# Attention product of an adaLN transformer layer in f32 instead of split f16: probabilities and values kept whole

## The chip, the cores and the metric

The kernel runs on one core of one Trainium2 chip. What counts is the device time of one execution in microseconds (us), here the median of three runs. A profile of one further execution goes with it.

## What is computed

One layer: modulated layernorm, attention with a sliding window and grouped heads, a projection, a residual, then a second modulated layernorm and a mixture of eight experts of which each token takes two. The change touches the attention alone. Cut to it:

```python
B, S, E = 2, 1024, 256        # tokens 2 x 1024, width 256
NQ, NKV, HD = 16, 4, 128      # 16 query heads share 4 key/value heads
WINDOW = 64
q, k, v = h @ Wq + bq, h @ Wk + bk, h @ Wv + bv      # q, k rotated (rope)
scores = where((j <= i) & (i - j <= WINDOW), q @ k.T / sqrt(HD), -inf)
weights = softmax(scores)
out = weights @ v
x = x + ga * (out @ Wo + bo)
```

## The kernel before, in words

Each engine's program is written out by hand. The 2048 tokens are four halves of 512; a half has 16 units (4 value heads by 4 tiles of 128 tokens), so there are 64 units. All engines walk over the same list of **slots** k = -10 to 81. In slot k the unit k is scored and its exponentials are taken, unit k-1 is transposed, unit k-2 meets the values (`attend`), and unit k-3 is projected. Beside that each slot has up to two **entries**: products of 128 x 512 that land in one of two PSUM banks called `ring` (queries "q", keys "k", values "v", transposes "ln" and "lt", router pieces "lg" and "rk"). The table `RING` says which entries a slot has; TensorE makes them in slot k, ScalarE and VectorE take them in slots k and k+1.

TensorE works in f16 with every operand split in a high and a low part: `three` multiplies high by high, high by low and low by high. So each operand is written twice: ScalarE writes the high half (`ACT.Copy`), VectorE the low half (the same value minus the high half).

What the change and the prediction speak of:

- **pT**, the transposed probabilities of a unit. TensorE transposes them into the bank `t_ps` (L644). ScalarE copies out the high half (L830), VectorE the low half (L1203), and the semaphore `s_pT_lo` lets TensorE go on with the next transpose and with `attend`, six matmuls of 256 columns (L514 to L516 with `o_ps<-pT,region`).
- **vals**, the values. A "v" entry is copied by ScalarE (L858) and VectorE (L1097), and SyncE's DMAs copy them, shifted by 64 partitions, into `valx`. Both lie in the big tile `region`.
- **neg_max** (L1187, VectorE) reads the scores; ScalarE's exponentials **exps** (L845) wait for it; **inv_sum** (L1220, VectorE) waits for them. **att** (L837 and L1211) takes `o_ps`, and `attend` of the next unit waits for the latter.
- The **weights of the experts** are split into `region` from slot 59 on (ScalarE L806, VectorE L1037). **rows_i** (L1178) are the row numbers by which GpSimd writes the routed tokens (L1364); for the third half they come in slot 63.

VectorE's order in a slot depends on the table:

```python
crowded = max(len(RING.get(k, ())), len(RING.get(k - 1, ()))) > 1
```

In a crowded slot it takes the entries, then neg_max, then pT's low half; otherwise pT's low half comes first, then neg_max. Of the 64 slots that have a pT copy (k = 2 to 65), 47 are crowded and 17 are not: 18, 34, 48 to 54, and 58 to 65. The slots of before can be counted in the trace by their neg_max: slot 28's starts at 240.14 us, slot 52's at 410.81 us.

Of the kernel before, what the change touches and what calls it, by code (L numbers as in the profile page):

```python
# [15 lines left out]
NQ, NKV, HD = 16, 4, 128  # L16
HG = NQ // NKV
# [3 lines left out]
P = 128  # L21
EC = E // P
TILES = S // P
ALL = B * TILES
TOKENS = B * S
HALF = TILES // 2
W_SCALE = 64.0
P_SCALE = 64.0
# [16 lines left out]
PER_HALF = NKV * HALF  # L45
UNITS = HALVES * PER_HALF
# [28 lines left out]
ORDER = [e for k in sorted(RING) for e in RING[k]]  # L75
ENTRIES = len(ORDER)
NTH = {e: n for n, e in enumerate(ORDER)}
VAL_AT = {e: n for n, e in enumerate(e for e in ORDER if e[0] == "v")}
ROPED = [e for e in ORDER if e[0] in "qk"]
SPLIT = [e for e in ORDER if e[0] in ("q", "k", "ln")]  # L80
NSPLIT = len(SPLIT)
# [36 lines left out]
def layer_kernel(nc, x, wq, bq, wk, bk, wv, bv, wo, bo, w_gate, w1, w3, w2, c_t, wmod,  # L118
                 cos_t, sin_t, mask_t, ident, ident16, identb, lower, tokens, bases, reverse, slot_nos, out):
    f32, f16, b16, i32, u32, u16 = (mybir.dt.float32, mybir.dt.float16, mybir.dt.bfloat16,  # L120
                                    mybir.dt.int32, mybir.dt.uint32, mybir.dt.uint16)
# [5 lines left out]
    with ExitStack() as ctx:  # L127
        def sb(name, shape, dt):
            return ctx.enter_context(nc.sbuf_tensor(name, shape, dt))

        def sem(name):
            return ctx.enter_context(nc.semaphore(name))
# [19 lines left out]


        vals_flat = carve(2 * TILES * NKV * HD)
        vals = vals_flat.rearrange("p (s t n) -> p s t n", s=2, t=TILES)
        valx_flat = carve(2 * TILES * NKV * HD)
        valx = valx_flat.rearrange("p (s t n) -> p s t n", s=2, t=TILES)
        cos_s = carve(2 * S).bitcast(f32)
        masks = carve(2 * 512).bitcast(b16).rearrange("p (a n) -> p a n", a=2)
        wq_f = valx_flat.bitcast(f32).rearrange("p (c n) -> p c n", c=EC)  # L160
# [6 lines left out]
        att = sb("att", [P, 2, 2, HG, P], f16)  # L167
        exps = sb("exps", [P, 2, 4, P], f32)
        probs = sb("probs", [P, 2, 4, P], f32)
        pT = sb("pT", [P, 2, 2, 512], f16)  # L170
        zrot = sb("zrot", [P, NZ, 512], f32)
        arot = sb("arot", [P, NA, 512], f32)
        sin_s = sb("sin_s", [P, S], f32)
# [131 lines left out]
        s_rotated_pool = sem("rotated_pool")  # L305
        s_split_hi = sem("split_hi")
        s_split_lo = sem("split_lo")
        s_val_hi = sem("val_hi")
        s_residual = sem("residual")
        s_scored = sem("scored")  # L310
        s_maxed = sem("maxed")
# [2 lines left out]
        s_normalized = sem("normalized")  # L314
        s_normalized_act = sem("normalized_act")
        s_probs_t = sem("probs_t")
        s_pT_hi = sem("pT_hi")
        s_pT_lo = sem("pT_lo")
        s_att_ps = sem("att_ps")
        s_att_hi = sem("att_hi")  # L320
        s_att_lo = sem("att_lo")
# [84 lines left out]
        def _(sp):  # L406
# [31 lines left out]
            for H in range(HALVES):  # L438


                sp.wait_ge(s_ring_freed, NTH[("v", H, 3)] + 1)
                lo, hi = H % 2 * HALF, (H % 2 + 1) * HALF
                first = lo or 1
                for s in range(2):
                    sp.dma_start(valx[0:64, s, lo:hi, :], vals[0:64, s, lo:hi, :]
                                 ).then_inc(s_vals_crossed[H % 2], 16)
                    sp.dma_start(valx[64:P, s, first:hi, :], vals[64:P, s, first - 1:hi - 1, :]
                                 ).then_inc(s_vals_crossed[H % 2], 16)

            sp.wait_ge(s_ring_filled, NTH[("q", UNITS - 1, 0)] + 1)  # L450

# [57 lines left out]
        def _(pe):  # L509
            mm = nc.tensor.matmul  # L510

            def three(out_ap, lhs, rhs, first, last):

                mm(out_ap, lhs(0), rhs(0), start=first, stop=False)  # L514
                mm(out_ap, lhs(0), rhs(1), start=False, stop=False)  # L515
                return mm(out_ap, lhs(1), rhs(0), start=False, stop=last)  # L516
# [119 lines left out]
            def transposed(k):  # L636
                pe.wait_ge(s_normalized, k + 1)
                pe.wait_ge(s_normalized_act, k + 1)
                if k == 0:
                    pe.wait_ge(s_wide_taken, 4)  # L640
                if k >= 1:
                    pe.wait_ge(s_pT_lo, k)
                for j in range(4):
                    last = nc.tensor.transpose(t_ps[:, j * P:(j + 1) * P], probs[:, k % 2, j, :], ident_f[:, :])  # L644
                last.then_inc(s_probs_t, 1)

            def attend(k):
                h, g, t = where(k)
                pe.wait_ge(s_pT_lo, k + 1)
                if k >= 1:  # L650
                    pe.wait_ge(s_att_lo, k)
                if k % PER_HALF == 0:
                    pe.wait_ge(s_vals_crossed[h % 2], (h // 2 + 1) * 64)
                o_v = o_ps[:, :].rearrange("p (h n) -> p h n", h=HG)
                for blk in range(2):
                    v = vals_of[blk]
                    last = three(o_v[:, :, blk * 64:(blk + 1) * 64],
                                 lambda s: v[:, s, t, g * HD:(g + 1) * HD],
                                 lambda s: pT[:, k % 2, s, blk * 256:(blk + 1) * 256].rearrange(
                                     "p (h n) -> p h n", h=HG), True, True)  # L660
                last.then_inc(s_att_ps, 1)

            def project(k):
# [103 lines left out]
        def _(act):  # L767
# [56 lines left out]
            for k in slot_list():  # L824
                if 0 <= k - 2 < UNITS:
                    u = k - 2
                    act.wait_ge(s_probs_t, u + 1)
                    if u >= 2:
                        act.wait_ge(s_att_ps, u - 1)
                    A(pT[:, u % 2, 0, :], t_ps[:, :], ACT.Copy, scale=P_SCALE).then_inc(s_pT_hi, 1)  # L830
                if 0 <= k - 3 < UNITS:
                    u = k - 3
                    g = u // HALF % NKV
# [14 lines left out]
                for e in RING.get(k, ()):  # L848
                    if e[0] in "qk":
                        swap(e)  # L850
                    elif e[0] == "v":
                        act.wait_ge(s_ring_filled, NTH[e] + 1)
                        if e[1] >= 2:

                            act.wait_ge(s_att_ps, PER_HALF * (e[1] - 1))
                            if e[1] % 2 == 0 and e[2] == 3:
                                act.wait_ge(s_att_ps, PER_HALF * (e[1] - 1) + 1)
                        A(vals[:, 0, e[1] % 2 * HALF + e[2], :], ring[NTH[e] % 2][:, :], ACT.Copy,  # L858
                          scale=1 / W_SCALE).then_inc(s_val_hi, 1)
                if 0 <= k < UNITS:  # L860
                    act.wait_ge(s_summed, k + 1)
                    if k >= 2:
# [101 lines left out]
        def _(dve):  # L964
# [116 lines left out]
            def take(e):  # L1081

                kind, i, j = e
                n = NTH[e]
                bank = ring[n % 2]
                if e in SPLIT_AT and SPLIT_AT[e] >= NA:
                    dve.wait_ge(s_split_lo, SPLIT_AT[e] - NA + 1)
                if kind in "kq":
                    col = bias_of(e)
                    half = (i if kind == "k" else i // PER_HALF) % 2  # L1090
                    dve.wait_ge(s_swapped, ROPED_AT[e] + 1)
                    last = S_(arot[:, SPLIT_AT[e] % NA, :], bank[:, :], bias_c[:, col:col + 1],  # L1092
                              cos_s[:, half * 512:(half + 1) * 512], ALU.add, ALU.mult)
                elif kind == "v":
                    dve.wait_ge(s_val_hi, VAL_AT[e] + 1)
                    t = i % 2 * HALF + j
                    last = S_(vals[:, 1, t, :], bank[:, :], 1 / W_SCALE, vals[:, 0, t, :],  # L1097
                              ALU.mult, ALU.subtract)
                else:
                    dve.wait_ge(s_ring_filled, n + 1)  # L1100
                    if kind == "ln":
                        last = V.tensor_scalar(arot[:, SPLIT_AT[e] % NA, :], bank[:, :],
                                               mod_c[:, 2 + j, i // 2:i // 2 + 1], mod_c[:, j, i // 2:i // 2 + 1],
                                               ALU.mult, ALU.add)
                    elif kind == "lt":
                        last = V.tensor_copy(h2T[:, j, :], bank[:, :])
                    elif kind == "lg":
                        last = V.tensor_copy(logit[:, :, :].rearrange("p t n -> p (t n)"), bank[:, 0:HALF * NX])
                    else:
                        link(V.tensor_tensor(place[:, :, :], bank[:, 0:HALF * NX].rearrange(  # L1110
                            "p (t n) -> p t n", n=NX), used_rows[:, :].unsqueeze(1).to_broadcast(G), ALU.add))
                        last = V.tensor_tensor(used_rows[:, :], bank[:, HALF * NX:(HALF + 1) * NX],
                                               used_rows[:, :], ALU.add)
                last.then_inc(s_ring_freed, 1)
# [75 lines left out]
            for k in slot_list():  # L1190
# [5 lines left out]
                if crowded:  # L1196
                    for e in RING.get(k - 1, ()):
                        take(e)
                    row_max(k)
                if 0 <= k - 2 < UNITS:  # L1200
                    u = k - 2
                    dve.wait_ge(s_pT_hi, u + 1)
                    S_(pT[:, u % 2, 1, :], t_ps[:, :], P_SCALE, pT[:, u % 2, 0, :], ALU.mult, ALU.subtract  # L1203
                       ).then_inc(s_pT_lo, 1)
                if not crowded:
                    row_max(k)
                if 0 <= k - 3 < UNITS:
# [131 lines left out]
        def _(pool):  # L1339
# [28 lines left out]
            for k in slot_list():  # L1368
# [20 lines left out]
                                        ).then_inc(s_turned, 1)  # L1389
                if k == -5:  # L1390
                    pool.wait_ge(s_wq_lo, 2 * EC)
                    Q.memset(valx[:, :, 0, :], 0.0).then_inc(s_pool_ready, 1)
                if k in NORM_AT:
                    rsqrt(NORM_AT[k])
                if 9 <= k % (2 * PER_HALF) < 9 + TILES and 0 <= k < UNITS:
# [100 lines left out]
```

## Time and profile before

| | us |
|---|---|
| median of 3 runs (770.37 to 771.95) | 771.56 |
| profiled execution, own time | 772.06 |
| its span in the trace | 770.2 |
| VectorE busy | 550.0 (71%) |
| TensorE busy | 585.1 (76%) |
| ScalarE busy | 483.8 (63%) |
| GpSimd busy | 380.5 (49%) |

The span runs from the first to the last instruction; the execution's own time has 1.86 us around it. Attention takes the stretch from about 55 to 492 us, the routing of the last half and the last splits that up to about 542 us, and the experts the rest. Busy shares are means over all of it.

### The profile page before, as it was taken

What the parts mean: (1) busy time and instruction counts of PE and PEld (TensorE: products, weight loads), DVE (VectorE), ACT (ScalarE), POOL (GpSimd) and SP (SyncE); (2) the same over time, 40 slices, a digit from 0 to 9 for tenths busy, and PEclk for the clock granted to TensorE, in tenths of its full rate; (3) what the DMA queues carried; (4) which work ended last, traced back from release to release, by engine and by line L of the source; (5) the groups of instructions that cost most, each with busy time, mean ns of one, the idle gap of its engine ahead of it and who ended that gap; (6) DMA issues with size and microseconds to landing.
All of it is one profiled execution on the core that took longest, in us unless ns stands there. A gap on an engine that the chain in (4) does not pass through costs nothing.

```text
span 770.2 us, 13835 instructions
## 1 busy us (share of the span) xinstructions
PE 585.1 (76%) x4211; PEld 394.0 (51%) x4245; DVE 550.0 (71%) x945; ACT 483.8 (63%) x1223; POOL 380.5 (49%) x336
## 2 busy tenths in 40 slices
PE   4945998899897878898777777520799999999900
PEld 3423665566674655675445565320466666666600
DVE  5687988889989999888989877998233333333346
ACT  3758899899897877898777787743133333333321
POOL 1476568776566668577587541574022222222224
PEclk9969999999999999999999998855799999999965
DMA  9710020000100000200000054653111111111163
GB/s 328 231 46 0 2 56 1 1 1 1 43 7 2 1 29 28 56 2 1 0 29 29 1 169 160 205 186 109 33 53 49 53 54 49 54 52 50 41 200 127
DMA packets 35063, 48.93 MB, mean 64 GB/s; under 512 B 5310, under 2 KB 26176, under 8 KB 34753
## 3 DMA queue, kind: packets, MB, share of 16 engines
q1 hardware_dynamic: 31600, 39.85, 16.6%
q0 software_dynamic: 3408, 8.41, 3.1%
q8 instruction: 28, 0.46, 0.3%
q14 instruction: 27, 0.21, 0.1%
HBM read 32.63 MB, written 12.60 MB: 59 GB/s over the span
## 4 chain that ended last, share of the span: by engine, by line
DVE 30%; PE 30%; ACT 18%; issue 11%; DMA 4%; POOL 3%; SPq 3%; POOLq 0%; ACTq 0%; DVEq 0%
ACT exps L845 10%; DVE q_s L1125 5%; PE score L514 3%; DVE neg_max L1187 3%; DVE arot L1092 3%; PE o_ps L514 3%; PE o_ps L515 2%; PE o_ps L516 2%; PE t_ps L729 2%; PE score L515 2%; PE y L514 2%; PE score L516 2%; PE y L515 2%; PE y L516 2%; POOL routed L1364 2%
## 5 line engine op out<-in xcount | busy, mean ns | idle before, releaser
L1388 POOL TENSOR_TENSOR zrot<-zrot,sin_s 128x512 f32<-128x512 f32 x80 | 112.5, 1415 | 33.1 <-ACT zrot L822 33.1
L845 ACT ACTIVATE exps<-score,neg_max 128x128 f32<-128x128 f32 x256 | 90.5, 367 | 59.5 <-DVE neg_max L1187 59.2
L1427 POOL DMA_INDIRECT results<-q_s,hT x39 | 38.4, 985 | 161.0 <-ACT q_s L930 161.0
L1374 POOL TENSOR_TENSOR arot<-arot,zrot 128x512 f32<-128x512 f32 x65 | 86.3, 1328 | 53.9 <-DVE arot L1092 52.7
L1379 POOL TENSOR_TENSOR probs<-exps,inv_sum 128x256 f32<-128x256 f32 x64 | 61.0, 953 | 85.4 <-DVE inv_sum L1220 85.3
L514 PE MATMUL ring<-hT,region 128*128 128x512 f16 x160 | 64.0, 400 | 50.1 <-DVE arot L1092 45.2
L676 PE MATMUL y<-region,att 128*128 128x256 f16 x768 | 97.2, 278 | 0.7 <-DVE att L1211 0.7
L924 ACT ACTIVATE q_s<-t_ps 128x512 f16<-128x512 f32 x39 | 23.3, 597 | 103.6 <-PE t_ps L729 103.6
L676 PEld LDWEIGHTS y<-region,att 128*128 128x128 f16 x768 | 76.5, 100 | 11.3 <-DVE att L1211 0.9
L1315 DVE SCALAR_TENSOR_TENSOR q_s<-y,q_s 128x512 f32<-128x512 f32 x39 | 27.0, 691 | 61.7 <-PE y L516 61.7
L1300 DVE TENSOR_TENSOR q_s<-t_ps,q_s 128x512 f16<-128x512 f32 x39 | 27.0, 692 | 60.7 <-ACT q_s L924 60.7
L1092 DVE SCALAR_TENSOR_TENSOR arot<-ring,bias_c,region 128x512 f32<-128x512 f32 x80 | 58.6, 743 | 9.2 <-ACT zrot L822 8.8
L516 PE MATMUL ring<-hT,region 128*128 128x512 f16 x160 | 64.4, 402 | 0.0
L515 PE MATMUL ring<-hT,region 128*128 128x512 f16 x160 | 64.0, 400 | 0.0
L1125 DVE TENSOR_TENSOR q_s<-arot,q_s 128x512 f16<-128x512 f32 x64 | 61.1, 957 | 0.0
L821 ACT ACTIVATE zrot<-ring,bias_c 64x512 f32<-64x512 f32 x80 | 54.8, 684 | 5.2 <-PE ring L516 3.1
L644 PE MATMUL t_ps<-ident_f,probs 128*128 128x128 f32 x256 | 40.7, 283 | 21.8 <-DVE pT L1203 21.5
L822 ACT ACTIVATE zrot<-ring,bias_c 64x512 f32<-64x512 f32 x80 | 54.5, 681 | 1.0
L845 ACT ACTIVATION_READ_ACCUMULATOR exps<-score,neg_max 128x1 f32 x256 | 52.5, 205 | 0.0
L514 PEld LDWEIGHTS ring<-hT,region 128*128 128x128 f16 x160 | 16.0, 100 | 70.2 <-DVE arot L1092 51.8
L644 PEld LDWEIGHTS t_ps<-ident_f,probs 128*128 128x128 f32 x256 | 30.0, 145 | 38.0 <-issue 32.8
L631 PE MATMUL score<-region,q_s 128*128 128x128 f16 x256 | 47.0, 221 | 2.4 <-DVE q_s L1125 0.6
(206 smaller groups left out, 1728.9 us busy)
## 6 DMA issues: line engine op xcount, KB each, us to landing
hT<-routed SPq DMA_DIRECT2D x39, 128.5 KB, 2.0
region<-results SPq DMA_DIRECT2D x16, 256.0 KB, 5.8
region<-region SPq DMA_DIRECT2D x12, 256.0 KB, 4.3
stage<-in_w SPq DMA_DIRECT2D x6, 512.0 KB, 5.5
hT<-in_w SPq DMA_DIRECT2D x6, 512.0 KB, 5.3
arot<-in_w SPq DMA_DIRECT2D x6, 512.0 KB, 4.0
q_s<-in_w SPq DMA_DIRECT2D x6, 512.0 KB, 5.2
x_s<-in_x SPq DMA_DIRECT2D x4, 512.0 KB, 7.1
```

Of the source, the lines that this page charges most:

```text
L514: mm(out_ap, lhs(0), rhs(0), start=first, stop=False)
L515: mm(out_ap, lhs(0), rhs(1), start=False, stop=False)
L516: return mm(out_ap, lhs(1), rhs(0), start=False, stop=last)
L644: last = nc.tensor.transpose(t_ps[:, j * P:(j + 1) * P], probs[:, k % 2, j, :], ident_f[:, :])
L676: last = mm(cols, att[:, k % 2, sa, n, :], wo_s[:, sw, g * HG + n, :], start=(g == 0 and n == 0 and i == 0 and u % 2 == 0), stop=(g == 3 a ...
L821: A(z[0:64], bank[64:P, :], ACT.Identity, bias=bias_c[64:P, col:col + 1])
L845: last = A(exps[:, k % 2, j, :], score[k % 2][:, j * P:(j + 1) * P], ACT.Exp, bias=neg_max[:, k % 2, j:j + 1], accum_out=row_sum[:, k % 2, ...
L1092: last = S_(arot[:, SPLIT_AT[e] % NA, :], bank[:, :], bias_c[:, col:col + 1], cos_s[:, half * 512:(half + 1) * 512], ALU.add, ALU.mult)
L1125: V.tensor_tensor(lo, src, hi, ALU.subtract).then_inc(s_split_lo, 1)
L1374: Q.tensor_tensor(a, a, zrot[:, r % NZ, :], ALU.add).then_inc(s_rotated_pool, 1)
L1379: Q.tensor_tensor(probs[:, k % 2, ACT_HEADS:], exps[:, k % 2, ACT_HEADS:], inv_sum[:, k % 2, ACT_HEADS:].unsqueeze(2).to_broadcast([P, 4 - ...
L1388: Q.tensor_tensor(z, z, sin_s[:, half * 512:(half + 1) * 512], ALU.mult).then_inc(s_turned, 1)
```

## The change

Values and probabilities stay f32 in one piece. `vals` and `valx` keep their bytes (two f16 halves become one f32). ScalarE alone copies pT out of PSUM, as f32; VectorE's low half is gone. VectorE alone writes the values, as f32; ScalarE's high half is gone. `attend` is two f32 matmuls of 256 columns in place of six f16 ones, and the values' shift takes two DMAs of twice the size in place of four.

```diff
-        vals = vals_flat.rearrange("p (s t n) -> p s t n", s=2, t=TILES)
+        vals = vals_flat.bitcast(f32).rearrange("p (t n) -> p t n", t=TILES)
-        valx = valx_flat.rearrange("p (s t n) -> p s t n", s=2, t=TILES)
+        valx = valx_flat.bitcast(f32).rearrange("p (t n) -> p t n", t=TILES)
-        pT = sb("pT", [P, 2, 2, 512], f16)
+        pT = sb("pT", [P, 2, 512], f32)
...
-                for s in range(2):
-                    sp.dma_start(valx[0:64, s, lo:hi, :], vals[0:64, s, lo:hi, :]
-                                 ).then_inc(s_vals_crossed[H % 2], 16)
-                    sp.dma_start(valx[64:P, s, first:hi, :], vals[64:P, s, first - 1:hi - 1, :]
-                                 ).then_inc(s_vals_crossed[H % 2], 16)
+                sp.dma_start(valx[0:64, lo:hi, :], vals[0:64, lo:hi, :]).then_inc(s_vals_crossed[H % 2], 16)
+                sp.dma_start(valx[64:P, first:hi, :], vals[64:P, first - 1:hi - 1, :]
+                             ).then_inc(s_vals_crossed[H % 2], 16)
...
             def transposed(k):
                 if k >= 1:
-                    pe.wait_ge(s_pT_lo, k)
+                    pe.wait_ge(s_pT_done, k)
...
             def attend(k):
-                pe.wait_ge(s_pT_lo, k + 1)
+                pe.wait_ge(s_pT_done, k + 1)
...
                 for blk in range(2):
-                    v = vals_of[blk]
-                    last = three(o_v[:, :, blk * 64:(blk + 1) * 64],
-                                 lambda s: v[:, s, t, g * HD:(g + 1) * HD],
-                                 lambda s: pT[:, k % 2, s, blk * 256:(blk + 1) * 256].rearrange(
-                                     "p (h n) -> p h n", h=HG), True, True)
+                    last = mm(o_v[:, :, blk * 64:(blk + 1) * 64], vals_of[blk][:, t, g * HD:(g + 1) * HD],
+                              pT[:, k % 2, blk * 256:(blk + 1) * 256].rearrange("p (h n) -> p h n", h=HG),
+                              start=True, stop=True)
...
-                    A(pT[:, u % 2, 0, :], t_ps[:, :], ACT.Copy, scale=P_SCALE).then_inc(s_pT_hi, 1)
+                    A(pT[:, u % 2, :], t_ps[:, :], ACT.Copy, scale=P_SCALE).then_inc(s_pT_done, 1)
...
-                        A(vals[:, 0, e[1] % 2 * HALF + e[2], :], ring[NTH[e] % 2][:, :], ACT.Copy,
-                          scale=1 / W_SCALE).then_inc(s_val_hi, 1)
...
-                    dve.wait_ge(s_val_hi, VAL_AT[e] + 1)
-                    t = i % 2 * HALF + j
-                    last = S_(vals[:, 1, t, :], bank[:, :], 1 / W_SCALE, vals[:, 0, t, :],
-                              ALU.mult, ALU.subtract)
+                    dve.wait_ge(s_ring_filled, n + 1)
...
+                    last = V.tensor_scalar(vals[:, i % 2 * HALF + j, :], bank[:, :], 1 / W_SCALE, None, ALU.mult)
...
-                if 0 <= k - 2 < UNITS:
-                    u = k - 2
-                    dve.wait_ge(s_pT_hi, u + 1)
-                    S_(pT[:, u % 2, 1, :], t_ps[:, :], P_SCALE, pT[:, u % 2, 0, :], ALU.mult, ALU.subtract
-                       ).then_inc(s_pT_lo, 1)
```

The order of VectorE's instructions shows where the removed copy stood. First VectorE in slots 51 and 52, which are not crowded; `score0` is slot 52's score bank. Before:

```order
L1203 SCALAR_TENSOR_TENSOR pT<-t_ps,pT 128x512
L1187 TENSOR_REDUCE neg_max<-score1 128x4
L1211 SCALAR_TENSOR_TENSOR att<-o_ps,bias_c,att 128x512
L1092 SCALAR_TENSOR_TENSOR arot<-ring0,bias_c,region 128x512
L1220 RECIPROCAL inv_sum<-row_sum 128x4
L1125 TENSOR_TENSOR q_s<-arot,q_s 128x8x64
L1133 TENSOR_TENSOR xn<-y0,gates 128x512
L1137 TENSOR_TENSOR x_s<-x_s,xn 128x512
L1203 SCALAR_TENSOR_TENSOR pT<-t_ps,pT 128x512
L1187 TENSOR_REDUCE neg_max<-score0 128x4
L1211 SCALAR_TENSOR_TENSOR att<-o_ps,bias_c,att 128x512
```

The same place now (the changed file's lines are numbered lower, L1174 is the former L1187):

```order
L1174 TENSOR_REDUCE neg_max<-score1 128x4
L1193 SCALAR_TENSOR_TENSOR att<-o_ps,bias_c,att 128x512
L1076 SCALAR_TENSOR_TENSOR arot<-ring0,bias_c,region 128x512
L1202 RECIPROCAL inv_sum<-row_sum 128x4
L1112 TENSOR_TENSOR q_s<-arot,q_s 128x8x64
L1120 TENSOR_TENSOR xn<-y0,gates 128x512
L1124 TENSOR_TENSOR x_s<-x_s,xn 128x512
L1174 TENSOR_REDUCE neg_max<-score0 128x4
L1193 SCALAR_TENSOR_TENSOR att<-o_ps,bias_c,att 128x512
```

The copy stood between the slot before's last work and neg_max, so neg_max now follows that work at once.

Second, VectorE in slot 28, which is crowded: two entries are taken ahead of neg_max. Before:

```order
L1092 SCALAR_TENSOR_TENSOR arot<-ring1,bias_c,region 128x512
L1092 SCALAR_TENSOR_TENSOR arot<-ring0,bias_c,region 128x512
L1187 TENSOR_REDUCE neg_max<-score0 128x4
L1203 SCALAR_TENSOR_TENSOR pT<-t_ps,pT 128x512
L1211 SCALAR_TENSOR_TENSOR att<-o_ps,bias_c,att 128x512
L1220 RECIPROCAL inv_sum<-row_sum 128x4
```

Now:

```order
L1076 SCALAR_TENSOR_TENSOR arot<-ring1,bias_c,region 128x512
L1076 SCALAR_TENSOR_TENSOR arot<-ring0,bias_c,region 128x512
L1174 TENSOR_REDUCE neg_max<-score0 128x4
L1193 SCALAR_TENSOR_TENSOR att<-o_ps,bias_c,att 128x512
L1202 RECIPROCAL inv_sum<-row_sum 128x4
```

Here the copy stood behind neg_max and ahead of the reciprocal, and only the distance between these two has less in it.

Third, TensorE from the transposes on, at the end of a slot with one entry. Before:

```order
L516 MATMUL ring0<-hT,region 128x512
L644 MATMUL t_ps<-ident_f,probs 128x128 x4
L514 MATMUL o_ps<-pT,region 128x4x64
L515 MATMUL o_ps<-pT,region 128x4x64
L516 MATMUL o_ps<-pT,region 128x4x64
L514 MATMUL o_ps<-pT,region 128x4x64
L515 MATMUL o_ps<-pT,region 128x4x64
L516 MATMUL o_ps<-pT,region 128x4x64
L676 MATMUL y1<-region,att 128x256 x12
L615 MATMUL score1<-region,ident_b 128x512
```

Now:

```order
L511 MATMUL ring0<-hT,region 128x512
L639 MATMUL t_ps<-ident_f,probs 128x128 x4
L651 MATMUL o_ps<-pT,region 128x4x64 x2
L669 MATMUL y1<-region,att 128x256 x12
L610 MATMUL score1<-region,ident_b 128x512
```

Nothing changes place; the six are two, and the projection and the next slot's scores follow them as before.

## Rows read from the trace of the kernel before

**Rows 1.** The page's head and the engines' busy time.

```profile
span 770.2 us, 13835 instructions
...
PE 585.1 (76%) x4211; PEld 394.0 (51%) x4245; DVE 550.0 (71%) x945; ACT 483.8 (63%) x1223; POOL 380.5 (49%) x336
```

**Rows 2.** Waits over the whole span: us in total, times, longest us.

```profile
ACT exps L845 <- DVE neg_max L1187: 59.2, 44, 2.7
...
PE t_ps L644 <- DVE pT L1203: 21.5, 26, 1.9
...
DVE neg_max L1187 <- PE score L633: 4.2, 7, 1.4
```

**Rows 3.** Waits in 382 to 432 us, slots 48 to 54.

```profile
ACT exps L845 <- DVE neg_max L1187: 12.5, 7, 2.7
```

**Rows 4.** Waits in 454 to 490 us, slots 59 to 65.

```profile
ACT exps L845 <- DVE neg_max L1187: 6.8, 5, 1.8
```

**Rows 5.** Timeline at slot 52, VectorE and ScalarE: start, duration, [idle before].

```profile
410.21 0.68 DVE L1203 SCALAR_TENSOR_TENSOR pT<-t_ps,pT 128x512 f16<-128x512 f32 x1
410.81 0.68 DVE L1187 TENSOR_REDUCE neg_max<-score 128x4 f32<-128x512 f32 x1
411.41 0.74 DVE L1211 SCALAR_TENSOR_TENSOR att<-o_ps,bias_c,att 128x512 f16<-128x512 f32 x1
...
411.52 0.37 ACT L845 ACTIVATE exps<-score,neg_max 128x128 f32<-128x128 f32 x1 [2.67 <-DVE neg_max L1187]
```

**Rows 6.** Timeline at slot 28, VectorE.

```profile
240.14 0.67 DVE L1187 TENSOR_REDUCE neg_max<-score 128x4 f32<-128x512 f32 x1
...
242.39 0.18 DVE L1220 RECIPROCAL inv_sum<-row_sum 128x4 f32<-128x4 f32 x1 [0.32 <-ACT exps L845]
```

**Rows 7.** Groups by line, whole span: busy us, mean ns of one | idle before.

```profile
L1203 DVE SCALAR_TENSOR_TENSOR pT<-t_ps,pT 128x512 f16<-128x512 f32 x64 | 43.6, 682 | 7.2 <-ACT pT L830 7.1
...
L1097 DVE SCALAR_TENSOR_TENSOR region<-ring,region 128x512 f16<-128x512 f32 x16 | 10.9, 680 | 1.5 <-ACT region L858 1.5
...
L1106 DVE COPY h2T<-ring 128x512 f32<-128x512 f32 x8 | 5.5, 683 | 0.3 <-PE ring L578 0.2
...
L830 ACT ACTIVATE pT<-t_ps 128x512 f16<-128x512 f32 x64 | 36.9, 577 | 0.0
...
L858 ACT ACTIVATE region<-ring 128x512 f16<-128x512 f32 x16 | 9.6, 597 | 3.0 <-PE ring L516 2.8
...
L894 ACT ACTIVATE gates<-o_ps 128x512 f32<-128x512 f32 x1 | 0.6, 581 | 0.0
```

**Rows 8.** Timeline of TensorE and its weight loads (PEld), two places.

```profile
26.41 1.88 PE L533 MATMUL o_ps<-q_s,probs 128*128 128x512 f32 x4
...
27.27 0.19 PEld L533 LDWEIGHTS o_ps<-q_s,probs 128*128 128x128 f32 x1 [0.24 <-issue]
...
242.65 0.27 PE L514 MATMUL o_ps<-pT,region 128*128 128x256 f16 x1
242.66 0.10 PEld L515 LDWEIGHTS o_ps<-pT,region 128*128 128x128 f16 x1
242.76 0.27 PE L515 MATMUL o_ps<-pT,region 128*128 128x256 f16 x1
```

**Rows 9.** The chain that ended last, pieces: start, us, what.

```profile
31.19 0.49 ACT region L858
...
304.24 1.31 PE y L676 x12
...
462.75 2.50 PE y L676 x12
...
472.02 0.60 DVE pT L1203
...
481.29 0.36 DVE rows_i L1178
...
500.49 1.86 POOL rstd L1351
```

More of the change, by code:

```diff
@@ L77 @@
 NTH = {e: n for n, e in enumerate(ORDER)}
-VAL_AT = {e: n for n, e in enumerate(e for e in ORDER if e[0] == "v")}
 ROPED = [e for e in ORDER if e[0] in "qk"]
@@ L307, in layer_kernel @@
         s_split_lo = sem("split_lo")
-        s_val_hi = sem("val_hi")
         s_residual = sem("residual")
@@ L316, in layer_kernel @@
         s_probs_t = sem("probs_t")
-        s_pT_hi = sem("pT_hi")
-        s_pT_lo = sem("pT_lo")
+        s_pT_done = sem("pT_done")
         s_att_ps = sem("att_ps")
@@ L652, in attend @@
                 if k % PER_HALF == 0:
-                    pe.wait_ge(s_vals_crossed[h % 2], (h // 2 + 1) * 64)
+                    pe.wait_ge(s_vals_crossed[h % 2], (h // 2 + 1) * 32)
                 o_v = o_ps[:, :].rearrange("p (h n) -> p h n", h=HG)
                 for blk in range(2):
-                    v = vals_of[blk]
-                    last = three(o_v[:, :, blk * 64:(blk + 1) * 64],
-                                 lambda s: v[:, s, t, g * HD:(g + 1) * HD],
-                                 lambda s: pT[:, k % 2, s, blk * 256:(blk + 1) * 256].rearrange(
-                                     "p (h n) -> p h n", h=HG), True, True)
+                    last = mm(o_v[:, :, blk * 64:(blk + 1) * 64], vals_of[blk][:, t, g * HD:(g + 1) * HD],
+                              pT[:, k % 2, blk * 256:(blk + 1) * 256].rearrange("p (h n) -> p h n", h=HG),
+                              start=True, stop=True)
                 last.then_inc(s_att_ps, 1)
@@ L850, in _ @@
                         swap(e)
[L851 to L857, printed above, removed]
-                        A(vals[:, 0, e[1] % 2 * HALF + e[2], :], ring[NTH[e] % 2][:, :], ACT.Copy,
-                          scale=1 / W_SCALE).then_inc(s_val_hi, 1)
                 if 0 <= k < UNITS:
@@ L1094, in take @@
                 elif kind == "v":
-                    dve.wait_ge(s_val_hi, VAL_AT[e] + 1)
-                    t = i % 2 * HALF + j
-                    last = S_(vals[:, 1, t, :], bank[:, :], 1 / W_SCALE, vals[:, 0, t, :],
-                              ALU.mult, ALU.subtract)
+                    dve.wait_ge(s_ring_filled, n + 1)
+                    if i >= 2:
+                        dve.wait_ge(s_att_ps, PER_HALF * (i - 1))
+                        if i % 2 == 0 and j == 3:
+                            dve.wait_ge(s_att_ps, PER_HALF * (i - 1) + 1)
+                    last = V.tensor_scalar(vals[:, i % 2 * HALF + j, :], bank[:, :], 1 / W_SCALE, None, ALU.mult)
                 else:
@@ L1391, in _ @@
                     pool.wait_ge(s_wq_lo, 2 * EC)
-                    Q.memset(valx[:, :, 0, :], 0.0).then_inc(s_pool_ready, 1)
+                    Q.memset(valx[:, 0, :], 0.0).then_inc(s_pool_ready, 1)
                 if k in NORM_AT:
```

## The prediction, written before the changed kernel ran

> **What bounds the kernel now.** I read the busy times first, then the waits, then the chain that ended last, and last the timeline of single slots. The busy times name no bound: TensorE is busy for 76% of the span and VectorE for 71% [rows 1]. The waits say more. ScalarE waits for VectorE's neg_max before the exponentials in 44 slots, 59.2 us in all, while neg_max waits for TensorE's scores only 7 times, 4.2 us [rows 2]. So in most slots VectorE is late, in a few ScalarE or TensorE is.
>
> One turn of the loop is: neg_max, exponentials on ScalarE, then the reciprocal and whatever else VectorE has in that slot, then the next neg_max. Two kinds of slots must be kept apart, since the removed copy stands at different places in them.
>
> In a slot that is not crowded pT's low half stands right before neg_max. At slot 52 the copy starts at 410.21 and neg_max at 410.81 us, 0.60 us later, and ScalarE has by then been idle for 2.67 us [rows 5]. The copy is on the path.
>
> In a crowded slot it stands behind neg_max. At slot 28 neg_max starts at 240.14 and the reciprocal at 242.39 us, after VectorE had waited 0.32 us for the exponentials [rows 6]. The copy and att fill a stretch that the exponentials set. Without the copy VectorE waits 0.60 us more and the reciprocal comes when it came. The copy is covered.
>
> **The change part by part.** The sum is made against the profiled execution's own time, 772.06 us (its span of 770.2 us [rows 1] and 1.86 us around it), 0.5 us above the median of 771.56 us.
>
> (a) *pT's low half, slots 18, 34 and 48 to 54.* The instruction takes 682 ns [rows 7], but what it holds up is the distance of starts, 0.60 us [rows 5]. In slots 48 to 54 ScalarE waits for neg_max every time, 12.5 us in 7 waits, 1.8 us each [rows 3], so it can start 0.60 us earlier in each. Slots 18 and 34 have the same order, and I count them as well, by that row. 9 x 0.60 = 5.4 us.
>
> (b) *Slots 58 to 65.* The chain runs through the copy here too (0.60 us at 472.02 us) [rows 9]; ScalarE's waits for neg_max are 6.8 us in 5, 1.4 us each [rows 4]. What ends the last half is another matter. In slot 63 VectorE writes the row numbers at 481.29 us, GpSimd then sends the third half's tokens, and it is free for the last norm's rstd at 500.49 us [rows 9]. GpSimd's stretch of 19.2 us between these starts begins with slot 63 and keeps its length, so copies in slots 64 and 65 give nothing. That leaves 58 to 63. In one of them, around 462.75 us, TensorE takes 2.50 us for the twelve projections that take 1.31 us elsewhere [rows 9], the lower of its two clock levels; there its own path to the next scores sets the time, and I count nothing. 5 x 0.60 = 3.0 us.
>
> (c) *VectorE no longer waits for ScalarE's pT.* It was idle for 7.1 us before the low half [rows 7]. In crowded slots that idle time lay under the exponentials. In about three of the other slots neg_max can start earlier by this too; ScalarE's slack beyond 0.60 us bounds it, and I take 0.2 us each, 0.6 us; bounds 0 and 2 us.
>
> (d) *The 47 copies in crowded slots.* Zero, by slot 28 [rows 6]. If their cover were gone, each would be worth 0.60 us, 28 us together.
>
> (e) *ScalarE's copy of pT* stays, now to f32. 577 ns before; a copy of the same shape to f32 took 581 ns [rows 7]. Zero.
>
> (f) *Values.* VectorE's instruction stays one: 680 ns before, and a copy of 512 f32 from the ring to f32 took 683 ns [rows 7]. It no longer waits for ScalarE, 1.5 us in all 16 [rows 7]. ScalarE loses 16 copies of 597 ns [rows 7], nearly all in slots where it waits for VectorE. One is on the chain, at 31.19 us before the first scores, 0.49 us [rows 9]; I add 0.2 us for slots where ScalarE is full. 0.7 us; bounds 0 and 3 us.
>
> (g) *TensorE's product.* The six f16 matmuls start 0.11 us apart [rows 8], 0.65 us a unit. No f32 matmul of 256 columns is in the trace. The nearest are those of 512 columns at L533: two instructions leave four records, 1.88 us in all, and one weight load of 0.19 us with 0.24 us of idle before it makes a distance of 0.43 us a record [rows 8]. Half the columns give 0.215 us a record, four records a unit, 0.86 us: 0.21 us more than before. The first load is 0.09 us longer than an f16 one of 0.10 us [rows 8] and may show, which gives 0.30 us. So 13 to 19 us over 64 units, on an engine with slack in most slots. I let 0.25 us reach the end in 8 slots, those like the one where the chain goes through the projection at 304.24 us [rows 9] into the next scores: -2.0 us. Bounds: nothing, and 47 x 0.30 = 14 us.
>
> The load matters since it must hide behind a matmul of half the length. By the rows it does, 0.19 us under 0.215 us. The Trainium skill, TensorE: Matmul & The Clock Gate, section on Fast Weight Load, says that the fast load is not on for FP32; the rows agree, 0.19 against 0.10 us. By the rule alone, with no load hidden, a unit would cost 4 x 0.19 us more and the sum would turn to slower; with the rows' overlap it does not.
>
> (h) *The transposes' wait.* TensorE waited 21.5 us for the low half before t_ps [rows 2]. Most goes; `attend` then still waits for att, and what is late next is the scores' own wait for VectorE and ScalarE. It pays for part of (g) and is in the 8 slots already. Zero.
>
> (i) *DMAs.* Two of twice the size for four, the same bytes, many slots ahead of their use. Zero.
>
> Sum: 5.4 + 3.0 + 0.6 + 0.7 - 2.0 = 7.7 us. 772.06 - 7.7 = 764.4 us, and beside the median of before 763.9 us; I say 764.0.
>
> **The rivals.** *Every copy pays.* If VectorE's instruction stream were the bound in crowded slots too, 64 x 0.60 = 38 us would go, about 733 us; half of them would give about 750. For it: 71% busy, and 44 waits of ScalarE for neg_max. Against it: the 0.32 us idle before slot 28's reciprocal. 8 in 100.
>
> *The tail keeps its time.* The last norm and the experts' weights come through a stretch with its own DMAs; if that, and not slot 63, sets the start of the experts, (b) is lost: 764 + 3 = 767 us, and about 769 with (c) and (f) lost as well. Against it: rows_i in slot 63 is on the chain. 15 in 100.
>
> *TensorE becomes the bound, slower.* In a crowded slot TensorE has two entries, scores, transposes, attention and projection, and 0.30 us more of them. If the path att, `attend`, projection, next scores decides in crowded slots, each loses 0.30 us against the 9.7 us gained: even at 32 of the 47, and with all 47, 14 - 9.7 = 4 us slower, 776 us. For it: TensorE is the busiest engine. Against it: neg_max waited for scores 7 times in 64. With weight loads that don't hide it would be far more, above 790 us. 13 in 100 together.
>
> *Gain and cost meet:* 24 to 32 slots of the kind just named, 770 to 772 us. 11 in 100.
>
> My forecast, 757 to 769 us with its bounds, has the remaining 53 in 100.
>
> **How the numbers follow.** About 0.2%, 1.5 us, is what a measurement of this kernel tells from no change. Faster: 53 + 8 + 14 of the tail's 15 = 75 in 100; same: 11 + 1 = 12; slower 13. The range leaves out most of *every copy pays* below and the slower case above: 755 to 771 us.
>
> **What the changed profile would show.** For (a) and (b): neg_max to neg_max in slots 49 to 54 shorter by 0.6 us each, ScalarE's waits in these slots shorter by as much. For (d): VectorE's idle time before inv_sum up from about 0.3 to 0.9 us in crowded slots, and their length kept. For (g): f32 matmuls of 256 columns 0.215 us apart, and neg_max waiting for scores not much more than 7 times. For (b): the experts begin earlier by the whole of the attention's gain. It is wrong if crowded slots grow or shrink by more than 0.1 us on the mean, or if the f32 matmuls stand 0.4 us apart.

## The result

The changed kernel took 766.16 us (median of 4 runs, 765.12 to 766.92) against 771.75 us for the kernel before in the same runs: ratio 0.9929, 95% interval 0.991 to 0.9949, so 5.5 us less, between 4 and 7 us. The forecast was 764.0 us, in the range of 755 to 771 us.

The page of the changed kernel, to be read beside [rows 1]:

```profile
span 765.1 us, 13491 instructions
...
PE 590.7 (77%) x4083; PEld 402.1 (53%) x4117; DVE 514.5 (67%) x881; ACT 476.0 (62%) x1207; POOL 380.5 (50%) x336
```

VectorE is busy 35.5 us less. The span fell by 5.1 us. So most of the work taken from VectorE became idle time. The waits over the whole span say where, beside [rows 2] (us in total, times, longest):

```profile
ACT exps L838 <- DVE neg_max L1174: 57.6, 40, 2.5
DVE inv_sum L1202 <- ACT exps L838: 50.6, 60, 2.8
...
PE o_ps L651 <- DVE att L1193: 22.5, 22, 2.7
...
DVE neg_max L1174 <- PE score L628: 9.8, 14, 2.3
```

Two of these lines in the kernel before:

```profile
DVE inv_sum L1220 <- ACT exps L845: 29.9, 64, 2.8
...
PE o_ps L514 <- DVE att L1211: 10.3, 13, 3.1
```

TensorE's wait for pT's low half, 21.5 us, is gone, and its wait for att rose by 12.2 us, from 10.3 to 22.5 us. neg_max waits for scores 14 times and not 7. The wait of inv_sum is the covered copy: it rose by 20.7 us, and in most of the crowded slots VectorE now waits about 0.9 us for the exponentials, in the others about 0.65 us. The timeline of slot 28, the place of [rows 6], shows one:

```profile
239.75 0.67 DVE L1174 TENSOR_REDUCE neg_max<-score 128x4 f32<-128x512 f32 x1
240.35 0.73 DVE L1193 SCALAR_TENSOR_TENSOR att<-o_ps,bias_c,att 128x512 f16<-128x512 f32 x1
242.00 0.18 DVE L1202 RECIPROCAL inv_sum<-row_sum 128x4 f32<-128x4 f32 x1 [0.92 <-ACT exps L838]
```

From neg_max to the reciprocal it takes 2.25 us, as before; the idle time rose from 0.32 to 0.92 us.

The new product and the values, groups by line, to be read beside [rows 7] and [rows 8]:

```profile
L651 PE MATMUL o_ps<-pT,region 128*128 128x256 f32 x256 | 68.5, 390 | 26.0 <-DVE att L1193 22.5 <-issue 3.3
...
L651 PEld LDWEIGHTS o_ps<-pT,region 128*128 128x128 f32 x256 | 43.9, 191 | 35.1 <-issue 31.6
...
L1085 DVE TENSOR_SCALAR region<-ring 128x512 f32<-128x512 f32 x16 | 10.8, 678 | 0.1
...
L823 ACT ACTIVATE pT<-t_ps 128x512 f32<-128x512 f32 x64 | 36.8, 575 | 0.0
```

Four records a unit, and VectorE's and ScalarE's copies to f32 cost what the ones to f16 did. How far apart the records stand is seen where TensorE itself is the chain that ended last:

```profile
93.32 0.44 PE t_ps L639 x4
93.76 0.86 PE o_ps L651 x4
94.62 1.31 PE y L669 x12
...
99.41 0.44 PE t_ps L639 x4
99.85 0.86 PE o_ps L651 x4
100.71 1.31 PE y L669 x12
...
102.94 0.70 DVE neg_max L1174
```

0.86 us for four, 0.215 us each; the loads of 0.191 us don't show. From product to product it is 6.09 us (5.88 us at the same place before the change), and nothing but TensorE is in between.

The starts of neg_max cut the attention into slots. Their lengths, in us, from neg_max to the next (the copy that stood ahead of slot k's neg_max is in the length of slot k-1):

| slots | before | changed | difference |
|---|---|---|---|
| 17, 18, 33, 34 | 24.63 | 22.31 | -2.3 |
| 19 and 35 | 13.60 | 14.52 | +0.9 |
| 47 to 53 | 48.90 | 46.95 | -1.95 |
| 57 to 62 | 35.37 | 31.85 | -3.5 |
| all others of 0 to 62 | 300.58 | 302.09 | +1.5 |

The last row has TensorE's product in it, and some chance: slots 1, 3, 12, 13, 36 and 46 differ by up to 2.5 us between executions of kernels that are the same there, and slots 55 and 56 were odd in two of the kernels below. To slot 63 the sum is 5.4 us, and the experts' first transposes start at 537.49 us and not 542.53 us, 5.0 us earlier.

Two of the slots in the third row, 49 and 52, went the wrong way. Timeline of slot 49 in the changed kernel, VectorE and GpSimd:

```profile
391.11 3.56 DVE L1112 TENSOR_TENSOR q_s<-arot,q_s 128x512 f16<-128x512 f32 x1
...
390.07 0.96 POOL L1346 DMA_INDIRECT routed<-pay,rows_i  x1 [0.31 <-issue]
391.06 1.27 POOL L1356 TENSOR_TENSOR arot<-arot,zrot 128x512 f32<-128x512 f32 x1
392.28 0.61 POOL L1361 TENSOR_TENSOR probs<-exps,inv_sum 128x256 f32<-128x256 f32 x1
392.86 1.26 POOL L1370 TENSOR_TENSOR zrot<-zrot,sin_s 128x512 f32<-128x512 f32 x1
```

The same slot in the kernel before:

```profile
392.57 1.61 DVE L1125 TENSOR_TENSOR q_s<-arot,q_s 128x512 f16<-128x512 f32 x1
...
392.37 1.26 POOL L1374 TENSOR_TENSOR arot<-arot,zrot 128x512 f32<-128x512 f32 x1 [0.48 <-DVE arot L1092]
393.59 1.06 POOL L1379 TENSOR_TENSOR probs<-exps,inv_sum 128x256 f32<-128x256 f32 x1
```

VectorE's operation from SBUF to SBUF is the same and took 3.56 us in place of 1.61. In both it ends some 0.55 us after a GpSimd operation ends: in the kernel before it is the first of GpSimd's three, now the last. What differs ahead of it is that GpSimd had waited 0.48 us for VectorE, and now comes straight from issuing a transfer. VectorE came earlier and GpSimd was late. The kernel before has two operations held up in the same way, in slot 35 (3.26 us) and in slot 51 (3.68 us); the changed one has four, in slots 35, 49, 51 and 52 (3.85, 3.56, 3.26 and 3.54 us).

### The profile page after: what moved, and what is told of

It reads as the page before. It is cut to its first block, busy times and chain, and to the rows that moved or that the text cites. A ratio compares the mean times of both kernels' runs of the same rounds, so it can differ in the third digit from the quotient of the medians.

```text
span 765.1 us, 13491 instructions
## 1 busy us (share of the span) xinstructions
PE 590.7 (77%) x4083; PEld 402.1 (53%) x4117; DVE 514.5 (67%) x881; ACT 476.0 (62%) x1207; POOL 380.5 (50%) x336
## 4 chain that ended last, share of the span: by engine, by line
PE 33%; DVE 30%; ACT 15%; issue 10%; DMA 4%; SPq 4%; POOL 3%; POOLq 0%; ACTq 0%; DVEq 0%
ACT exps L838 8%; DVE q_s L1112 4%; DVE neg_max L1174 3%; DVE arot L1076 3%; PE score L509 3%; PE y L669 2%; PE o_ps L509 2%; PE t_ps L722 2%; PE o_ps L510 2%; PE o_ps L511 2%; PE y L511 2%; PE y L509 2%; PE score L511 2%; PE y L510 2%; PE score L510 2%
## 5 line engine op out<-in xcount | busy, mean ns | idle before, releaser
L1356 POOL TENSOR_TENSOR arot<-arot,zrot 128x512 f32<-128x512 f32 x65 | 88.2, 1357 | 48.8 <-DVE arot L1076 47.4
L669 PE MATMUL y<-region,att 128*128 128x256 f16 x768 | 95.6, 275 | 1.8 <-DVE att L1193 1.8
L651 PE MATMUL o_ps<-pT,region 128*128 128x256 f32 x256 | 68.5, 390 | 26.0 <-DVE att L1193 22.5
L651 PEld LDWEIGHTS o_ps<-pT,region 128*128 128x128 f32 x256 | 43.9, 191 | 35.1 <-issue 31.6
L1112 DVE TENSOR_TENSOR q_s<-arot,q_s 128x512 f16<-128x512 f32 x64 | 59.1, 925 | 0.0
L1193 DVE SCALAR_TENSOR_TENSOR att<-o_ps,bias_c,att 128x512 f16<-128x512 f32 x64 | 47.6, 744 | 9.5 <-ACT att L830 9.5
```

The lines of the kernel that those rows point to most:

```text
L651: last = mm(o_v[:, :, blk * 64:(blk + 1) * 64], vals_of[blk][:, t, g * HD:(g + 1) * HD], pT[:, k % 2, blk * 256:(blk + 1) * 256].rearrange ...
L669: last = mm(cols, att[:, k % 2, sa, n, :], wo_s[:, sw, g * HG + n, :], start=(g == 0 and n == 0 and i == 0 and u % 2 == 0), stop=(g == 3 a ...
L1112: V.tensor_tensor(lo, src, hi, ALU.subtract).then_inc(s_split_lo, 1)
L1356: Q.tensor_tensor(a, a, zrot[:, r % NZ, :], ALU.add).then_inc(s_rotated_pool, 1)
```

## The experiments

The theory after the result: the copies in uncrowded slots are the whole gain, 8 to 10 us; TensorE's product costs 2 to 3 us; and VectorE's long operations behind GpSimd give back some 4 us in slots 35, 49, 51 and 52. The rivals: every copy pays a little; the product is free; the long slots are TensorE's doing. Ratios are to the kernel before on the same chip.

**Which copies pay, and what the product costs.** Four kernels. In the first the copy is left out with the old product:

```diff
-                    S_(pT[:, u % 2, 1, :], t_ps[:, :], P_SCALE, pT[:, u % 2, 0, :], ALU.mult, ALU.subtract
-                       ).then_inc(s_pT_lo, 1)
-                    A(pT[:, u % 2, 0, :], t_ps[:, :], ACT.Copy, scale=P_SCALE).then_inc(s_pT_hi, 1)
+                    A(pT[:, u % 2, 0, :], t_ps[:, :], ACT.Copy, scale=P_SCALE).then_inc(s_pT_lo, 1)
-                                 lambda s: pT[:, k % 2, s, blk * 256:(blk + 1) * 256].rearrange(
+                                 lambda s: pT[:, k % 2, 0, blk * 256:(blk + 1) * 256].rearrange(
```

> The kernel before with VectorE's copy of pT's low half out; the six f16 matmuls stay and read the high half in the low half's place (the low half of the probabilities is left out), the values stay as they were. So the copy is removed and nothing is paid on TensorE. Theory: what the change gained on VectorE was about 8 us (0.6 us in most of the slots that are not crowded) and TensorE's product took 2 to 3 us of it: this kernel is at about 763.5 us, 2 to 3 us below the changed one. Rival, the product is free and the copies gained only 5.5 us: 766 us, the same as the changed kernel.

764.46 us, ratio 0.9901 (0.9887 to 0.9915), 7.6 us less than before and 2.2 us less than the change gives. The product and the values together cost about that; the two intervals leave 0.3 to 4 us. neg_max waited for scores 10 times here, against 7 before and 14 with the f32 product. Slots 35, 49 and 52 are as long here as in the changed kernel (8.67, 7.15 and 7.72 us), with the old product: these long slots are not the f32 product's doing.

In the other three the changed kernel gets a copy back, into a spare tile; `copied(k)` is true in all slots, in the crowded ones, or in the others:

```diff
+                if 0 <= k - 2 < UNITS and copied(k):
+                    u = k - 2
+                    dve.wait_ge(s_pT_hi, sum(copied(j) for j in range(2, k + 1)))
+                    S_(spare[:, :], t_ps[:, :], P_SCALE, pT[:, u % 2, :], ALU.mult, ALU.subtract
+                       ).then_inc(s_pT_done, 1)
                 if not crowded:
                     row_max(k)
```

> The changed kernel with a VectorE copy of 512 from t_ps into a spare tile at the old place in every slot, on which the transposes and the product wait as before: only the f32 product and the values' part of the change are left. Theory: 2 to 3 us for the product less 0.5 us for the values, so slower than the kernel before, about 773.5 us. Rival, the product is free: 771 us, no difference.

772.06 us, ratio 0.9999 (0.9987 to 1.001). My expectation of 773.5 us failed: with all copies in place the f32 product and the values together cost less than 1 us by the interval. The three slots 5 to 7, where TensorE is the chain, are 0.2 us longer each there too; but slots 8, 26 and 44 are 0.2 to 0.3 us shorter.

> The changed kernel with that spare copy in the 47 crowded slots alone. Theory: they lie under the exponentials, so it stays within 1 us of the changed kernel, 766 to 767 us. Rival, every copy pays a little (47 of 64 of the gain): about 770 us.

767.04 us, ratio 0.9942 (0.9922 to 0.9961). As expected: 47 copies put back cost 0.13%, 1.0 us, which lies inside both intervals (by the slots that don't vary by chance it is 0.4 us).

> The changed kernel with the spare copy in the 17 slots that are not crowded alone. Theory: nearly all of the gain is here, so it is as slow as with all copies, about 773 us. Rival, every copy pays: 767 to 768 us.

772.29 us, ratio 1.0012 (1.0 to 1.0025). 17 copies put back take the whole gain. The two kernels settle the place: the slots that are not crowded. With these copies back slots 35, 49 and 52 are also as short as before the change (8.08, 6.74 and 6.40 us), so they are long only where these copies are out.

**Where the expected gain went.** GpSimd's row transfers of the second half, one a slot and no longer two:

```diff
-                    if (h := tail_at(k, d)) is not None and h < HALVES - 1:
+                    if (h := tail_at(k, d)) is not None and h < HALVES - 1 and h != 1:
...
+                if 47 <= k < 55:
+                    c, tile = divmod(k - 47, HALF)
+                    if tile == 0:
+                        set_places(1, c, pay)
+                    route(1, c, pay, (tile,))
```

> The changed kernel; GpSimd's eight row transfers of the second half are issued one a slot in slots 47 to 54 in place of two a slot in 48 to 51. Theory: VectorE's L1112 took 3.6 us in slots 49 and 52 and not 1.6, because GpSimd, late by two transfers, ran its three tensor operations back to back, and VectorE's operation from SBUF to SBUF stood still until the last of them; that gave back about 3.9 us. With one transfer a slot GpSimd is in time, both take 1.6 us again, and the time falls by 3 to 4 us to about 762.5 us. Rival, the slots are long for TensorE's product or by chance: no change, 766 us.

761.6 us, ratio 0.9878 (0.9854 to 0.9903): 3.9 us below the changed kernel, as the theory said. The slots fell where they had been long: 49 from 7.17 to 6.15 us, 51 from 7.17 to 5.41, 52 from 7.73 to 5.88. One was hit anew, 53, from 6.83 to 7.63 us. Its timeline has the pattern again, GpSimd's arot straight behind a transfer:

```profile
412.29 3.78 DVE L1112 TENSOR_TENSOR q_s<-arot,q_s 128x512 f16<-128x512 f32 x1
...
411.36 1.06 POOL L1346 DMA_INDIRECT routed<-pay,rows_i  x1 [0.20 <-issue]
412.44 1.27 POOL L1356 TENSOR_TENSOR arot<-arot,zrot 128x512 f32<-128x512 f32 x1
```

> The kernel before with the same spreading. Theory: there one instruction of that kind (3.7 us in slot 51) was hit, so 1.5 to 2 us less than before, about 770 us, and the change is worth 7.5 us between two kernels with spread transfers. Rival: no difference, 771.7 us.

772.37 us, ratio 0.9997 (0.9983 to 1.0012). A miss: no gain is seen, though the interval leaves room for 1.3 us. Slot 51 did fall, from 7.87 to 6.73 us, which is less than the 1.5 us that I named. In the profiled execution slot 46 was 0.6 us longer and the stretch from slot 63 to the experts another 0.9 us, but both vary by chance: in the control with both halves spread, further below, whose program is the same there, that stretch takes 64.03 us and not 64.93, and slot 46 takes 6.60 or 7.40 us in two of the other kernels with one program up to there.

> The changed kernel with the transfers of the first and of the second half one a slot (slots 31 to 38 and 47 to 54). Theory: slot 35, longer by 0.6 us than before the change, has VectorE's L1124 at 3.85 us for the same reason, so another 0.5 to 2 us below the kernel with the second half alone spread, about 761.5 us, unless ScalarE then waits for the last transfer in slot 39.

759.64 us, ratio 0.9846 (0.9826 to 0.9867), the fastest of all that compute the whole layer. Slot 35 fell from 8.68 to 7.57 us. (Slot 36 was short as well, but it was so in other kernels that don't move its transfers.)

> The kernel before with both halves' transfers spread, the control for the spread kernels. Theory: with VectorE's copies in place GpSimd's delay hits little, so within 2 us of the kernel before, 770 to 772 us; the change is then worth 11 to 12 us between spread kernels, of which the uncrowded copies are 10. Rival, spreading is a gain of its own: 765 us or less.

770.13 us, ratio 0.9955 (0.9937 to 0.9972). Spreading both halves is worth 3.5 us (2 to 5 by the interval) to the kernel before as well, more than the 2 us I allowed. Slot 35 fell from 8.09 to 7.08 us and 51 from 7.87 to 6.74, 2.1 us together; slot 36, one of those that vary by chance, fell by 1.2 us. Between the two spread kernels the change is worth 1.1%, 8.4 us, against 5.5 us between the unspread ones; I had expected 11 to 12 us. In slots 47 to 53 it is 4.6 us (47.76 to 43.12) and not 1.95.

> The kernel before with both halves' transfers spread and pT's low copy out, the six f16 matmuls reading the high half twice (the low half of the probabilities is left out). Against the changed kernel with the same spreading it gives the price of the f32 product alone. Theory: 2 us below that one, about 757.6 us. Rival, the product costs nothing: 759.6 us.

757.86 us, ratio 0.9808 (0.9792 to 0.9824), 0.38% or 2.9 us below the spread kernel with the f32 product. That is the second price of the product and the values, near the first of 2.2 us; the intervals leave 0.9 to 5 us.

**How near TensorE is.** The changed kernel with each product twice:

```diff
-                for blk in range(2):
+                for blk in (0, 1, 0, 1):
```

> The changed kernel with each f32 product made twice (the same result written again), 0.86 us more a unit on TensorE. Theory: TensorE's path decides in some ten slots now and has 0.2 to 1 us of slack in about thirty more, so 15 to 25 us slower than the changed kernel, 781 to 791 us. Rival, TensorE has slack nearly everywhere: under 5 us slower.

781.35 us, ratio 1.0127 (1.0102 to 1.0151), 15.3 us slower than the changed kernel (1.27% + 0.71%), the lower end. Over 64 units that is 0.24 us each of the 0.86 us added. neg_max's waits for scores:

```profile
DVE neg_max L1174 <- PE score L628: 28.3, 32, 2.6
```

32 times against 14. Slots 5, 6, 7, 19, 20, 25, 41 and 43, each with two f16 entries of values, queries or keys, all took 6.95 us: TensorE's own time with the doubled product, 0.86 us above the 6.09 us of the changed kernel.

**The last half's rstd.** In the changed kernel GpSimd's rstd starts 2.2 us after its input does (495.46 and 493.30 us), in the kernel before 0.4 us after it (500.49 and 500.13 us). Timeline of the changed kernel, VectorE and GpSimd, and behind it the idle time of VectorE:

```profile
493.30 0.18 DVE L1040 TENSOR_SCALAR var_eps<-mean_var 128x4 f32<-128x4 f32 x1
...
493.83 1.61 POOL L1346 DMA_INDIRECT routed<-pay,rows_i  x1 [0.31 <-issue]
495.46 1.05 POOL L1333 TENSOR_TENSOR rstd<-var_eps,power 128x4 f32<-128x4 f32 x1
...
496.55 4.42 DVE L1054 SCALAR_TENSOR_TENSOR xn<-x_s,mean_var,gates 128x256 f32<-128x256 f32 x1 [1.95 <-POOL rstd L1333]
```

Behind the row numbers of slot 63 rstd comes 19.80 us in the changed kernel and 19.20 us before the change; GpSimd's last transfer ahead of it took 1.61 us and not 0.96. So the third half's second set of transfers was put behind it, in the kernel with both halves spread:

```diff
-(34, 1, (0, 1)), (35, 1, (2, 3))
+(36, 1, (0, 1)), (37, 1, (2, 3))
```

> The kernel with both halves' transfers spread, and the third half's second set of transfers issued in slots 68 and 69, behind the last norm's rstd on GpSimd, and no longer in slots 66 and 67, ahead of it. Theory: after the change rstd starts 2 us after its input is there, since GpSimd is still sending; that is what the routing stretch took back. 1.5 to 2.5 us less than with the spreading alone, about 757.8 us. Rival, the routing of the last half sets the start of the experts anyway: no difference, 759.6 us.

761.56 us, ratio 0.9849 (0.9834 to 0.9865): no difference. The chain that ended last shows what took its place:

```profile
489.22 1.95 POOL rstd L1333
...
497.55 6.04 DMA routed<-pay,rows_i
503.67 1.06 ACT pay L886
504.72 0.95 ACT zrot L888
505.67 0.96 ACT region L799
```

rstd came 1.9 us sooner behind the row numbers (17.90 us), but ScalarE's pay now waits for the transfers that moved behind rstd, and from rstd to the experts it takes 45.1 us and not 42.2. One wait was traded for another.

## Why the prediction was right, and by how much it was off

The direction and the mechanism held, and the time lay in the range. It was 2.2 us too low: 7.7 us forecast, 5.5 us measured. That it came so near is in part luck, since (a) was too large by more than that and (c) and (g) made up for some of it. Term by term, by the slot lengths of one execution:

- **(a), 5.4 us for slots 18, 34 and 48 to 54.** The copies ahead of 18 and 34 gave more (17 and 33 fell by 0.86 and 0.87 us). In 47 to 53, where seven copies should have given 4.2 us, 1.95 us came. This is the step that failed: "it can start 0.60 us earlier in each". Four of the seven did: 0.60 us in slots 47, 48 and 53, and in slot 50, which has 0.6 us of (c) beside it. But slots 49 and 52 became 0.4 and 1.3 us longer, since VectorE's next operation then stood behind three of GpSimd's and not one. Slot 35 is 0.6 us longer: there it stood behind three in both kernels, and longer in the changed one. Spreading the transfers of this half brought 3.9 us, of which slot 51 gives 1.1 us to the kernel before too. With the transfers spread in both kernels the copies give nearly what was forecast: 4.6 us in 47 to 53, with some 0.6 us of (c) in it.
- **(b), 3.0 us for 58 to 63.** 3.5 us, of which 0.4 us belong to (c). The slot in which TensorE had run at its lower clock level was not an exception: length 60, where I counted nothing, fell by 0.83 us as well and 61 by 0.60. The clock was not low there in the changed kernel: the granted clock was 0.72 on the mean in 460 to 466 us before the change, and 1.00, the 2.4 GHz level, in 454 to 466 us after it, and the twelve projections took 1.47 us in the timeline and not 2.67. Why it stayed up is not shown. Length 58 did not fall (5.20 and 5.29 us). "Keeps its length" was nearly right for GpSimd's stretch, 19.80 us and not 19.20: that is the 0.6 us which the way from slot 63 to the experts took back (64.60 us and not 64.00).
- **(c), 0.6 us.** Too small, within its bounds: 0.26 us in slots 17 and 33 each beyond the copy, 0.4 us in 57, and 0.6 us in 50, where VectorE had waited 1.42 us for ScalarE's pT. That is 1.5 us. Slots 18 and 34 fell by another 0.3 us each, which no term had; they are 5.56 us again with the uncrowded copies put back.
- **(d), zero for 47 crowded copies.** Right, shown by putting them back (1.0 us, within the intervals) and by the 0.92 us of idle time. The 48 lengths with no copy ahead of an uncrowded neg_max grew by 0.04 us on the mean, inside the 0.1 us named.
- **(e), (f).** The copies to f32 cost what they did to f16. The gain of 0.7 us for the values is resolved only ahead of slot 0: the first neg_max starts at 54.9 to 55.3 us in the eight kernels with the changed values and at 55.3 to 56.1 us in the five with the old ones, 0.5 us earlier on the mean.
- **(g), -2.0 us.** The duration was right to the digit, 0.215 us a record and 0.86 us a unit, and the load did hide. The Trainium skill (TensorE: Matmul & The Clock Gate, section on Fast Weight Load) says that the fast load is not on for FP32; the loads agree, 191 ns against 99 for the f16 ones, and since they stayed hidden the rule decided nothing. What reached the end is 2.2 and 2.9 us by the two pairs of kernels, and less than 1 us where the copies are kept. The slots bring these together. Leaving out those that vary (1, 3, 12, 13, 36, 46, 55 and 56), the way from slot 0 to slot 63 is 1.5 and 1.1 us longer with the f32 product in the two pairs, and 1.1 and 0.9 us longer than before the change in the kernels with the uncrowded and with all copies put back. So one price of 0.9 to 1.5 us fits all four, and the 2.0 us was somewhat large. The rest of the 2.2 and 2.9 us is not the product: from rstd to the experts, where no such product is made, the two kernels that leave pT's low half out take 41.25 and 41.20 us and their partners 42.03 and 42.16. Why is open.
- **(h).** TensorE's wait of 21.5 us for pT's low half is gone, and the wait for att rose by 12.2 us (10.3 to 22.5 us), as named. neg_max was to wait for scores "not much more than 7 times"; it was 14 times.

Of the rivals, *every copy pays* fell with the two kernels that put copies back. *TensorE becomes the bound* is true in a few slots alone; with twice the product it was true in half of them. *The tail keeps its time* fell, all but 0.6 us.

## What to carry to other kernels

Ask where in its engine's order a removed instruction stood, and count only the places that no other engine's time covers: 47 of 64 copies were worth nothing that the runs resolve, 17 were worth the whole gain. Then ask what the engine runs into when it comes earlier: here it was GpSimd, still issuing transfers, and moving these was worth 6.4 us to the changed kernel and 3.5 us to the one before. A price paid on an engine with slack has to be read from the slots in which that engine is the chain, not from its busy share.

## What the runs showed of the hardware that I had not expected

VectorE's operations from SBUF to SBUF stretch beside GpSimd's tensor operations: 0.66 us alone, 1.61 us behind one of 1.27 us, 3.26 to 3.85 us behind three in a row. In all of them the end is about 0.55 us after the end of a GpSimd operation, so the length depends on where VectorE's operation starts. In the cases looked at (slots 35 and 51 of the kernel before, slots 35, 49, 51 and 52 of the changed one, slot 53 of the spread one) the long form came when GpSimd's first operation followed straight on a transfer issue, and the short one (slots 49, 50, 52 and 53 of the kernel before, 50 and 53 of the changed one) when GpSimd had waited for VectorE first. The transfer alone does not decide it: in slot 35 of the changed kernel with both halves spread GpSimd's arot (291.74 us) also came straight from a transfer, and VectorE's operation behind it took 1.81 us. Nor does the order of starting: in slot 49 of the changed kernel VectorE's operation had started 1.2 us ahead of GpSimd's second and still ended behind the third. Beside these operations GpSimd's probs took 0.61 us when VectorE stood still and 1.06 us when it did not. What decides who goes first is not shown.
